# The order of VectorE's work at the seam between two attention phases

### What does this kernel compute?

```python
h = h + attn(layernorm(h))            # phase 2; adds its output to h
x = layernorm(h)                      # input of phase 3, per token
h1 = shift_token(x)                   # second half of the features moved by one token
q, k, v = split(h1 @ wqkv, 3)
q = q / clip(norm(q), 1e-12) * q_scale
k = k / clip(norm(k), 1e-12) * k_scale
q = q * cos * scale + rotate_half(q) * sin * scale
k = k * cos / scale + rotate_half(k) * sin / scale
o = local_attention(q, k, v)          # windows of 128 tokens, one look back
```

### What does the change do?

Only VectorE's program is touched, and only the order of its calls. Block 0's first two rotations move behind the last early half; the variance of group 1 moves behind both rotations, directly ahead of the normalization of group 1; and the memsets move ahead of half 1, where they stood between halves 1 and 2. The same instructions are issued, with the same waits.

```diff
                     x0_variance(0)
                     early_half(M2 + 4, lambda: x0_norm(0))
                     split_in(0, 0)
+                    early_half(M2 + 5)
+                    rotate(0, 0, 0, 0)
+                    rotate(0, 0, 1, 1)
                     x0_variance(1)
-                    rotate(0, 0, 0, 0)
-                    early_half(M2 + 5)
                     x0_norm(1)
-                    rotate(0, 0, 1, 1)
-                    half(1)
                     fills()
-                    for h in range(2, M3 + 6):
+                    for h in range(1, M3 + 6):
                         half(h)
```

### Where does the old version spend its time?

The page is one execution under the profiler, slowest core; times in us unless marked ns, Lnnn a source line. Parts: engine busy times, 40 slices in busy tenths (PEclk is TensorE's granted clock), DMA queues, the critical chain, the costliest instruction groups (busy, mean ns, idle before and its releaser), DMA issues.

```text
span 1362.3 us, 26380 instructions
## 1 busy us (share of the span) xinstructions
PE 1244.2 (91%) x9057; PEld 1065.0 (78%) x9057; DVE 970.2 (71%) x2602; ACT 923.7 (68%) x2023; POOL 634.2 (47%) x697
## 2 busy tenths in 40 slices
PE   2799999999999993899977888999999999999986
PEld 2699888989988993677755566888788888888876
DVE  5767666666667746898786886778787888877532
ACT  2455765565676642889956778788778788888633
POOL 6523421442343214455334566556556566555523
PEclk9799999999999997999987999999999999999988
DMA  7300010010000004000010002000100000000010
GB/s 170 98 1 14 32 33 1 14 64 1 1 1 1 1 0 115 1 17 14 12 65 1 2 5 87 5 6 5 47 5 6 17 4 13 20 21 21 20 32 16
DMA packets 34881, 33.75 MB, mean 25 GB/s; under 512 B 11340, under 2 KB 31424, under 8 KB 34752
## 3 DMA queue, kind: packets, MB, share of 16 engines
q1 hardware_dynamic: 33856, 29.91, 7.2%
q0 software_dynamic: 768, 2.10, 1.0%
q10 hardware_dynamic: 128, 0.04, 0.0%
HBM read 25.75 MB, written 4.19 MB: 22 GB/s over the span
## 4 chain that ended last, share of the span: by engine, by line
PE 41%; ACT 8%; DVE 4%; POOL 3%; issue 3%; DMA 2%; SPq 1%; ACTq 0%; DVEq 0%; POOLq 0%
PE w_ring L1633 2%; PE w_ring L1635 2%; PE w_ring L1634 2%; PE w_ps_p L1663 2%; PE w_ring L1713 2%; PE a_ps L845 2%; PE w_ring L1714 2%; PE w_ring L1715 2%; PE w_ps_a L1681 2%; PE w_ring L1640 2%; DMA w_xs<-X 2%; PE w_ring L1725 2%; PE w_ps_d L1656 1%; PE w_ps_d L1653 1%; PE w_ring L1726 1%
## 5 line engine op out<-in xcount | busy, mean ns | idle before, releaser
L360 ACT ACTIVATE t_gf<-t_ps_f,t_fb_cur 128x512 f32<-128x512 f32 x128 | 87.9, 687 | 166.0 <-PE t_ps_f L280 164.3
L508 DVE TENSOR_TENSOR t_g_lo<-t_gf,t_g_hi 128x512 fp32r<-128x512 f32 x128 | 94.2, 738 | 81.2 <-ACT t_g_hi L362 80.4
L293 PE MATMUL t_ps_o<-t_w_hi,t_g_hi 128*128 128x256 f32 x512 | 145.9, 285 | 0.9 <-DVE t_g_lo L508 0.9
L295 PE MATMUL t_ps_o<-t_w_hi,t_g_lo 128*128 128x256 f32 x512 | 144.9, 283 | 0.0
L294 PE MATMUL t_ps_o<-t_w_lo,t_g_hi 128*128 128x256 f32 x512 | 144.9, 283 | 0.0
L1713 PE MATMUL w_ring<-w_nh,w_w_hi 128*128 128x256 f32 x384 | 114.5, 298 | 12.8 <-DVE w_gate L2241 6.1
L644 POOL TENSOR_TENSOR t_rs<-t_ve,t_neghalf 128x4 f32<-128x4 f32 x32 | 38.5, 1203 | 181.3 <-DVE t_ve L469 180.0
L2196 DVE COPY w_pt<-w_ps_p 128x384 f32<-128x384 f32 x128 | 70.5, 551 | 60.2 <-PE w_ps_p L1663 59.0
L278 PE MATMUL t_ps_f<-t_nh,t_w_hi 128*128 128x512 f32 x256 | 103.5, 404 | 7.9 <-DVE t_nl L607 3.6
L1714 PE MATMUL w_ring<-w_nh,w_w_lo 128*128 128x256 f32 x384 | 109.2, 284 | 0.0
L1715 PE MATMUL w_ring<-w_nl,w_w_hi 128*128 128x256 f32 x384 | 109.1, 284 | 0.0
(11 more groups left out here) (290 smaller groups left out, 4375.4 us busy)
## 6 DMA issues: line engine op xcount, KB each, us to landing
t_raw<-in_L_tok_w SPq DMA_DIRECT2D x8, 1024.0 KB
out<-X SPq DMA_DIRECT2D x14, 256.0 KB, 2.1
raw<-in_L_ffn_wqkv SPq DMA_DIRECT2D x2, 1536.0 KB, 6.8
raw<-in_L_ffn_w SPq DMA_DIRECT2D x4, 682.0 KB, 5.0
w_raw_o<-out SPq DMA_DIRECT2D x8, 256.0 KB, 3.1
w_xs<-X SPq DMA_DIRECT2D x16, 127.0 KB
w_raw<-in_L_ffn_w SPq DMA_DIRECT2D x2, 640.0 KB
t_raw_d<-in_L_tok_D SPq DMA_DIRECT2D x4, 256.0 KB
```

Source lines behind the costliest of these rows:

```text
L293: pe.matmul(out, g_hi[:, j % 4, tok], w2_hi[:, j, :], start=(j == 0 and t % 2 == 0), stop=False, skip_group_check=True)
L295: mm = pe.matmul(out, g_lo[:, j % 4, tok], w2_hi[:, j, :], start=False, stop=(j == FC - 1 and t % 2 == 1), skip_group_check=True)
L360: act.activation(gf[:, j % 2, :], ps_f[:, j % 2, :], ACT.Gelu, bias=fb_cur[:, j:j + 1]).then_inc(pf_free, 1)
L508: dve.tensor_tensor(g_lo[:, j % 4, :], gf[:, j % 2, :], g_hi[:, j % 4, :].bitcast(F32), ALU.subtract).then_inc(g_split, 1)
```

### How fast was the old version?

| | before |
|---|---|
| time, median of 3 runs | 1358.64 us (1355.3 to 1364.02) |
| profiled execution: time, span | 1364.02 us, 1362.3 us |
| TensorE (PE) busy | 1244.2 us, 91% |
| VectorE (DVE) busy | 970.2 us, 71% |
| ScalarE (ACT) busy | 923.7 us, 68% |
| GpSimd (POOL) busy | 634.2 us, 47% |

### What did the forecast say?

Bound by VectorE's start of half 1 while phase 3's pipeline fills, not TensorE's throughput: 6.4 us later, less 1.33 us of memsets, 5.1 us, less about 1 us absorbed, leaves about 4 us: 1362.6 us, range 1357 to 1369 us.

### What happened to the run time?

Slower: a run takes 0.56% more time than it did.

The changed kernel takes 1368.27 us (median of 9 runs, 1362.64 to 1372.32) beside 1359.68 us for the kernel before on the same chip (9 runs, 1355.3 to 1364.23). The ratio is 1.0056, with a 95% interval of 1.0034 to 1.0078: 0.56% slower, 7.6 us of 1359.68, the interval reaching from 4.6 to 10.6 us. Fifteen further runs of the changed kernel took 1361.38 to 1372.73 us, with a median of 1367.34, and one took 6593.95 us, of which there is no trace and which is in no median here. The profiled execution took 1366.47 us with a span of 1364.7 us. Busy times hardly moved (PE 1241.3, DVE 970.3, ACT 923.6, POOL 634.0 us), as nothing but an order changed. Of the two rotations only the first changed sides of the wait for the projection; the second stood behind the last early half already and moved only ahead of the normalization.

What follows compares the result with a forecast made beforehand.

Steps and rivals of the forecast that it cites:

- What binds the seam: Filling of phase 3's pipeline: not TensorE's throughput; TensorE waits for VectorE, 3.48 us for block 0's rotations.
- The ledger of half 1's start: VectorE before half 1: variance 2.01, first rotation 1.95, root wait 1.13 and memsets 1.33 make it about 6.4 us later.
- The memsets given back at half 2: VectorE ahead of half 2: memsets no longer stand there, giving back 1.33 us, so 5.1 us late there.
- About 1 us absorbed by the small waits of halves 2 and 3: From half 2 on TensorE's work soon fills the time; about 1 us of delay absorbed, about 4 us left.
- The arrival of the projection: Block 7's output projection, at 705.95 us before, arrives unchanged, as it hangs on TensorE alone.
- TensorE's clock as the way to 1374 us: TensorE's wait of about 10 us, not 3.48, keeps its clock low: about 1374 us; over 1% slower had chance 0.06.

### Why was the prediction right in direction and low in size?

The prediction expected the kernel to lose about 4 us and it lost 7.6. It had the cause, the late start of VectorE's half 1, and the direction right, and three sizes wrong: the start itself, what is given back behind it, and what later waits absorb.

The main cause of the 0.56% is that VectorE starts half 1 of the third phase late: 12.07 us after the add of the last projection in place of 3.89 us, 8.18 us later, because work that used to fill its wait for that projection now stands behind it. The kernel before, with nothing reordered but with memsets that hold half 1 back to 12.21 us after the add, took 1367.11 us, 0.59% more than before and as much as the change costs. Putting the variance and the first rotation back ahead of the wait brought the kernel to 0.12% over before, not to be told from no difference.

Point by point:

- **What binds the seam.** The prediction said that TensorE waits for VectorE there, and that VectorE's start of half 1 matters. That held, as the kernel with the held-back half 1 shows. The rival that came up with the trace after, GpSimd's root (the inverse square root that the normalization needs) standing ahead of its rotary sums, fell: with the root moved behind the sums, these started about 4.7 us sooner after the add, and the kernel was still 0.58% over before.
- **The ledger of half 1's start.** The prediction summed variance 2.01, first rotation 1.95, wait for the root 1.13 and memsets 1.33 us to 6.4 us. Each of these terms held (2.0, 1.85, 1.12 and 1.33, together 6.3), and 1.9 us of the measured 8.18 are in none of them. The missing term, which the prediction put at nothing, is the normalization, 3.27 us in place of 1.37: GpSimd, which waited for the late variance, ran its two rotary sums beside it. Two of the four normalizing instructions took 1.34 and 1.35 us in place of 0.40, one beside each sum. The Trainium skill's page "SBUF — State Buffer", section "Who interferes with whom", says that VectorE and GpSimd share a port pair as an exclusive lock, that tensor_scalar can enter a mode that needs it, and that whoever comes second waits for the other's whole instruction. The traces agree: with GpSimd idle the four took 1.37 and 1.38 us, beside one sum 2.33 and 2.35, beside two 3.27, and each sum stretched one instruction of the four to about its own length. No run here shows in which mode the instruction ran.
- **The memsets given back at half 2.** The prediction subtracted 1.33 us, as they no longer stand ahead of half 2. The traces speak against this step: from the start of half 1 to the first softmax reciprocal the changed kernel took 28.36 us without the memsets, the kernel before 27.68 us with them. Ahead of the last rotation in that stretch VectorE waited 2.00 us for a square of ScalarE where it had waited 0.60 us. With the memsets alone put back between halves 1 and 2, the add and the first reciprocal were 39.16 us apart in place of 40.43. So the memsets had been hidden in that slack; the times of that kernel (0.63% over before) are too coarse to show the 1.3 us.
- **About 1 us absorbed by the small waits of halves 2 and 3.** None was seen. In seven kernels the stretch from the start of half 1 to the first reciprocal took 27.7 to 28.5 us, however late it began, shortest in the kernel before, and the 6.3 us between the two traces at the first reciprocal were 6.3 us at the last. These waits are waits along the same chain and move with it.
- **The arrival of the projection.** The prediction called it unchanged. The change did not move it, but it is not the same in every trace: it came 5.0 to 5.1 us after block 0's split in three of the seven, with a granted clock of TensorE of 1.00 between the two, and 6.6 us after it in the other four, with 0.74. The changed kernel had 5.06 us, and the kernel with GpSimd's root moved 6.58, though up to the add both run the same instructions.
- **Why 7.6 and not 8.2.** The traces from the add to the first reciprocal say 8.9 us (8.2 for the start and 0.7 for the stretch behind it). The projection came 1.5 us sooner in the profiled changed kernel than in the profiled kernel before, 5.06 us in place of 6.57, and 7.35 us were left. That is the luck of this pair: the kernel before idled 1.59 us ahead of its add, so an arrival 1.5 us sooner would have served it as well. The interval of the times, 4.6 to 10.6 us, holds all of these figures and cannot tell them apart.
- **TensorE's clock as the way to 1374 us.** Not seen. From 710 to 720 us the granted clock was 0.54 after and 0.83 before, so it did fall, but the stretch behind it grew by 0.7 us, and with TensorE idle for all of those ten microseconds, in the kernel with the held-back half 1, by 0.46 us. So in this stretch the lower clock and all else together cost under 1 us, where 1374 us is 11 us above the forecast; how much of it is the clock's is open.

### What carries over to other kernels?

When an engine with an in-order list waits for something that does not depend on it and the others wait for that engine, work that fits into the wait is free ahead of it and is paid in full behind it. In this kernel's pipeline fill the late start of the leading engine was carried to the end, to within the 1.5 us by which the traces scatter. When work is moved, check for each piece whether its old place was a wait (then moving it away gains nothing) and what now runs beside it on GpSimd. An engine's later waits are no reserve if they are for engines that themselves follow its own delayed work.

### What did the hardware show that was not expected?

An SBUF-to-SBUF tensor_scalar of 128x256 on VectorE took 0.40 us alone and up to 1.36 us when GpSimd ran a 128x512 addition of 1.27 us beside it. Of four in a row only the one that began just after the addition was slow: with the variance and the first rotation put back, the first of the four began at 707.14 us and took 0.41 us, the addition began at 707.30 us, the second of the four at 707.5 us took 1.36 us, and the last two took 0.40 us each; the addition itself hardly suffered (1.37 and 1.39 us beside the normalization in the two runs with one sum, 1.26 to 1.29 alone). So it is VectorE, on the chain, that pays.
